# Part of the input loads of an attention and FFN kernel issued from ScalarE's queue

### What does this kernel compute?

```python
xn = _layernorm(x)
x = x + attn(xn, Wq, Wk, Wv, Wo, Wqp, Wkp, lambda_raw) + ffn(xn, w_gate, w_up, w_down)

# attn:
q, k, v = split(x @ Wq), split(x @ Wk), split(x @ Wv)
q_amp, k_amp = _amp_norm(q), _amp_norm(k)               # softplus, then divided by its rms
q_phi, k_phi = pi * tanh(split(x @ Wqp)), pi * tanh(split(x @ Wkp))
scores = q @ k.T * scale + lam * (q_cos @ k_cos.T + q_sin @ k_sin.T) * scale   # q_cos = q_amp * cos(q_phi), ...
out = (softmax(causal(scores)) @ v) @ Wo
# ffn:
out = (silu(x @ wg.T) * (x @ wu.T)) @ wd.T              # weights are int32 / 127
```

### What does the change do?

The second half of x (tiles 2 and 3), Wq, Wk and Wv are issued by ScalarE on its own queue, in that order, in front of its table load. SyncE issues the first half of x, then Wqp, lambda, Wkp and Wo. Before, SyncE issued both halves of x, Wqp, Wv, Wq, Wk, lambda, Wkp, Wo. GpSimd's loads are as they were (the "f" entries of the list are cast on the way and issued there).

```diff
+SCALAR_LOADS = (0, 1, 4)
@@ block.sync
-            for n in range(2):
-                sp.dma_start(x_in[:, 2 * n:2 * n + 2], x_rows[:, 2 * n:2 * n + 2]).then_inc(x_loaded[n], 16)
+            sp.dma_start(x_in[:, 0:2], x_rows[:, 0:2]).then_inc(x_loaded[0], 16)
             for token in LOADS.split():
                 what, n = token[0], int(token[1:])
-                if what == "w":
+                if what == "w" and n in SCALAR_LOADS:
+                    continue
+                elif what == "w":
                     sp.dma_start(raw[n] if n < 5 else w_o[:], (wq, wk, wqp, wkp, wv, wo)[n]).then_inc(w_loaded[n], 16)
@@ block.scalar
         def _(act):
+            act.dma_start(x_in[:, 2:4], x.rearrange("(p i) d -> p i d", i=NT)[:, 2:4]).then_inc(x_loaded[1], 16)
+            for n in SCALAR_LOADS:
+                act.dma_start(raw[n] if n < 5 else w_o[:], (wq, wk, wqp, wkp, wv, wo)[n]).then_inc(w_loaded[n], 16)
             act.preload_act_table_set(EXP_SET)
```

### What did one profiled run look like?

The page is one execution under the profiler, slowest core; times in us unless marked ns, Lnnn a source line. Parts: engine busy times, 40 slices in busy tenths (PEclk is TensorE's granted clock), DMA queues, the critical chain, the costliest instruction groups (busy, mean ns, idle before and its releaser), DMA issues.

```text
span 92.1 us, 2423 instructions; the slowest of 8 cores (91.2 to 92.1 us)
## 1 busy us (share of the span) xinstructions
PE 85.2 (93%) x973; PEld 50.2 (55%) x973; DVE 64.0 (70%) x105; ACT 58.2 (63%) x83; POOL 35.7 (39%) x40
## 2 busy tenths in 40 slices
PE   5998999899999999999999999999999999999900
PEld 3785654584424544443445474573579646589900
DVE  2869889919999999998899856598577004471330
ACT  5011999990789999789669977993596265700000
POOL 5894000075897105999491796630000000000000
PEclk9999999999999999999999999999999999999996
DMA  1689999665005100337310056160000000000050
GB/s 49 203 214 311 224 200 147 139 237 170 4 0 190 37 7 2 114 117 280 128 52 7 0 172 229 63 231 0 7 0 2 7 0 0 0 7 0 26 188 28
DMA packets 5509, 8.73 MB, mean 95 GB/s; under 512 B 744, under 2 KB 2296, under 8 KB 5496
## 3 DMA queue, kind: packets, MB, share of 16 engines
q1 hardware_dynamic: 5064, 7.36, 23.9%
q0 software_dynamic: 432, 1.18, 8.1%
HBM read 4.46 MB, written 0.52 MB: 54 GB/s over the span
## 4 chain that ended last, share of the span: by engine, by line
PE 54%; ACT 20%; POOL 6%; issue 6%; DVE 5%; DMA 3%; ACTq 0%; POOLq 0%; DVEq 0%
PE ps_m L966 14%; PE ps_ot L984 10%; PE ps_w L804 6%; PE ps_w L812 6%; PE ps_w L860 5%; PE ps_w L906 4%; DMA x_in<-in_x 3%; PE ps_m L826 2%; PE ps_w L923 2%; ACT feat_c L524 2%; POOL amp_work L295 2%; ACT feat_t L514 2%; ACT amp_work L463 2%; PE ps_m L923 2%; DVE stats L604 2%
## 5 line engine op out<-in xcount | busy, mean ns | idle before, releaser
L555 ACT ACTIVATE probs<-ps_m 128x1024 f32<-128x1024 f32 x20 | 19.6, 1020 | 8.3 <-PE ps_m L826 8.1
L679 DVE TENSOR_REDUCE row_max<-ps_m 128x2 f32<-128x1024 f32 (+2 forms) x14 | 12.3, 908 | 0.2 <-PE ps_m L826 0.2
L966 PE MATMUL ps_m<-stacks 64*128 64x512 f16 (+3 forms) x128 | 12.1, 298 | 0.1
L837 PE MATMUL ps_ot<-still 128*128 128x256 bf16 x68 | 10.6, 315 | 1.1 <-POOL still L381 1.1
L679 DVE TENSOR_REDUCE row_max<-ps_w 128x2 f32<-128x768 f32 (+2 forms) x10 | 7.6, 794 | 4.3 <-PE ps_w L826 4.3
L984 PE MATMUL ps_ot<-probs,v_all 128*32 128x512 f32 (+3 forms) x128 | 10.1, 438 | 0.0
L837 PEld LDWEIGHTS ps_ot<-still 128*128 128x128 bf16 x68 | 7.3, 113 | 3.3 <-POOL still L381 1.1
L804 PE MATMUL ps_w<-x_hi,w_f 128*128 128x512 f16 x32 | 8.9, 380 | 0.1
L698 DVE STREAM_TRANSPOSE w_f<-ps_ot 128x512 f32<-128x512 f32 x4 | 2.8, 708 | 8.3 <-PE ps_ot L984 8.3
L966 PE MATMUL ps_m<-strips 64*128 64x512 f16 (+3 forms) x64 | 7.6, 296 | 0.0
L966 PEld LDWEIGHTS ps_m<-stacks 64*128 64x128 f16 x128 | 4.6, 94 | 3.1 <-issue 1.4
(11 more groups left out here) (130 smaller groups left out, 188.1 us busy)
## 6 DMA issues: line engine op xcount, KB each, us to landing
stacks<-cs_part SPq DMA_DIRECT2D x8, 256.0 KB, 2.5
stacks<-dot_part SPq DMA_DIRECT2D x4, 256.0 KB, 2.4
stacks<-cs_part SPq DMA_DIRECT2D x8, 128.0 KB, 2.1
x_in<-in_x SPq DMA_DIRECT2D x2, 256.0 KB, 3.2
strips<-dot_part SPq DMA_DIRECT2D x4, 128.0 KB, 2.6
out<-x_in SPq DMA_DIRECT2D x2, 256.0 KB, 2.8
w_gu<-in_w_gate POOLq DMA_DIRECT2D x1, 384.0 KB, 9.2
w_d<-in_w_down POOLq DMA_DIRECT2D x1, 384.0 KB, 11.1
```

Source lines behind the costliest of these rows:

```text
L555: act.activation(probs[:, q, f], m_banks(s), ACT.Exp, scale=SCORE).then_inc(exp_done, 1)
L679: ins = dve.tensor_reduce(row_max[:, j, q, qt, f % 2::2], m_banks(s)[:, :, c0:c1], AX_X, ALU.max)
L837: pe.matmul(ps_o[:, half * S // 2:(half + 1) * S // 2], still[:, 0:P], still[:], start=True, stop=True)
L966: pe.matmul(banks[:, bank, col:col + width], v[:, KEY, kt * P:(kt + 1) * P], v[:, QRY, kt * P:S], start=(half == 0 and n < 2), stop=False)
```

### How fast was the old version?

| what | value |
|---|---|
| median time, three runs | 94.10 us |
| profiled execution: its own time | 93.97 us |
| profiled execution: span of the slowest core | 92.1 us (others 91.2 to 91.9) |
| TensorE matmul busy | 85.2 us (93% of the span) |
| VectorE / ScalarE / GpSimd busy | 64.0 / 58.2 / 35.7 us |
| granted TensorE clock of the core | 0.992 of full speed |
| share of x's load in the chain that ended last | 3% |
| ScalarE's table load, first of three | 1.28 us |

### What was expected?

The prediction took x to set the end of the kernel's head. Terms: 0 from the weights, 0 from the second half, 0 to +0.1 from the first, so 94.1 us; it predicted 94.15 us, 93.8 to 94.6.

### Did it help?

The kernel now needs 1.3% more time.

With the change the kernel is slower: the ratio to the kernel before is 1.0132, with a 95% interval from 1.0089 to 1.0176, that is 1.2 us of 94.14 us. That is under 2%, but clear of the noise. The median over six executions is 96.50 us (94.87 to 96.95) against 94.14 us (93.98 to 94.50) in six of the kernel before. The three executions behind the ratio took 94.87, 94.99 and 96.19 us; in the last one core has a span of 94.3 us at a clock of 1.000, so the loss can be larger than in the profiled execution without any fall of the clock.

What follows compares the result with a forecast made beforehand.

Steps and rivals of the forecast that it cites:

- Issuing the second half 0.4 us earlier gives nothing: At the kernel's head: x's second half had landed by the third statistics, about 4.6 us, so earlier issue gains 0.
- The first half lands up to 0.7 us later, which costs 0 to 0.1 us: At the head: both halves of x share the DMA engines, first up to 0.7 us later, costing 0 to +0.1 us.
- 0.95 us of lateness is hidden behind GpSimd's fill: First xn tile, 1.355 us against 0.400: VectorE held by GpSimd's fill until 7.96 us, hiding some 0.95 us of lateness.
- The weights crowd the first half: Strongest way to slower: Wqp and Wq at about 1.2 us make it 1.4 us late, 0.95 hidden, total 94.6 us.
- The weights give nothing: ScalarE's roundings: Wq landed at 9.5 us, ScalarE came to it at 10.10 us behind transposed x; gain 0.
- The table load has 1.8 us to spare: ScalarE's head: four transfers take 1.7 us, so its table load ends at 3.8 us, well before 5.61; no cost.

### Why was the prediction wrong?

It forecast 94.15 us within 93.8 to 94.6 us, with no change as the likeliest case. The ratio measured is 1.0132 (1.0089 to 1.0176), and the median of all executions is 96.5 us. The main cause: the first half of x has lost its head start. Before, it was alone for 0.45 us, then x's second half and the weights followed it on the same queue; now the second half starts beside it on another queue, and weights follow on both at 1.18 us, while it is under way. It was in at 3.5 to 4.8 us on all cores before and at 4.1 to 6.6 us after, and a core on which it came at 6.6 us had its first transpose at 10.04 instead of 8.3 us and a span of 93.1 us, where the cores with x at 4.1 to 4.5 us had 91.2 to 91.7 us. The kernel's time is that of its slowest core. The step that failed is thus the forecast's term of 0 to 0.1 us for the later first half.

Point by point:

- "Issuing the second half 0.4 us earlier gives nothing": right. On four cores it did land a little earlier, at 4.2 to 4.6 us, but their first transposes still began at 8.29 to 8.38 us, where seven of the eight cores before had 8.27 to 8.36 us; on the others it landed at 5.7 to 6.7 us, where it had been 4.5 to 6.0 us.
- "The first half lands up to 0.7 us later, which costs 0 to 0.1 us": this is the step that failed. It was later by 0.3 us on core 0, 2.6 us on core 1 and 2.5 us on core 2, and the kernel lost 1.2 us. The 0.7 us was read from one core's trace, where the statistics ran through without a second wait, and taken as a bound for all. On five of the eight cores of that same profiled execution VectorE waited again for the second half, until 5.0 to 6.0 us. In the changed kernel the two halves landed within 0.2 us of each other on all eight cores, so the first half now waits for what the second half always waited for, and on three cores, at 6.29 to 6.62 us, for more than that.
- "0.95 us of lateness is hidden behind GpSimd's fill" of a constant tile, during which VectorE's normalising is held up: the mechanism fits, the size was one core's again. With x at 4.23 us the four xn tiles took 2.08 us beside the fill; with x at 6.62 us, behind it, 1.38 us. But in the kernel before they took 2.32 us only on core 0 and 2.34 us on core 7, 1.87 us on core 1, and 1.40 and 1.38 us on cores 3 and 6, where nothing was left to hide behind. On core 1 the end of the statistics moved by 2.2 us and the transposes by 1.7 us: 0.5 us was hidden. No run took the fill away.
- "The weights crowd the first half" was named only as the strongest way to slower, 1.4 us late and 94.6 us. This is what happened, and it was larger. With the weights on ScalarE's queue and x serial on SyncE's the kernel took 97.5 to 97.7 us, ratio 1.0378, with x in at up to 7.14 us; with the second half of x moved and the weights left on SyncE's queue behind the first, ratio 1.0063, and a median of 95.53 us against 94.04 us over all its executions, half of which had a core with a fallen clock. With both halves together and no weight issued before they were in, no core had x later than 5.08 us.
- "The weights give nothing": right for Wq, and one was missed. Wv, the last of ScalarE's issues, landed at 14.0 instead of 8.0 us on core 1, and ScalarE waited 0.51 us for it there. On the two slowest cores the chain that ended last therefore begins with Wv and not with x. It is still the small part: a later step of ScalarE stood 6.46 us behind the first transpose there and 6.29 us on a core that had x late and Wv in time, so Wv cost some 0.2 us of that core's 1.9 us.
- "The table load has 1.8 us to spare": right; it ended at 4.28 us on core 1, half a microsecond later than forecast, and ScalarE then waited 4.05 us more. With the load put ahead of the weights in the program it ran from 1.17 us and the weights were issued as before, at 1.20 us; the kernel took 95.4 to 96.5 us, so an early load brings nothing back.
- Not thought of: TensorE fills its wait with 42 zero matmuls and no more. Where they ran out 2.45 us before the transposes, in that same kernel with the early table load, the granted clock was 0.50 from about 11 to 14 us, and the span 94.4 us against 92.4 us on a core that got x 0.3 us sooner but whose zeros lasted until 0.80 us before. The three slowest executions of the changed kernel have such a core (94.9 to 95.1 us, mean clock 0.972 to 0.982); no trace of them is at hand, so that it is the same event is likely, not shown. With 16 more zeros in the changed kernel two executions took 94.99 and 95.23 us with no clock under 0.991, but a third had a core at 0.982.

The Trainium skill's page "DMA: Bandwidth & Descriptors", section "Issuing engines are not separate DMA queues", says that transfers started by different engines run on the same 16 DMA engines and interleave, and that starting them from several engines saves only the time of issue. The traces agree: the two halves on two queues landed at 6.55 and 6.74 us, together, and what the change saved, 0.4 us of issue, bought nothing. The Trainium skill's same page, section "Queues, rings and completion order", says that each DMA engine goes round its queues packet by packet. The landings fit that: Wq, started on one queue beside x on the other, took 6.6 us to x's 6.4 us on the core where x was latest (7.14 us).

What stays open: why x takes until 6.6 us on some cores and 4.2 us on others. The record shows a pattern. In the changed kernel one core of each pair, 0 or 1, 2 or 3, 4 or 5, 6 or 7, is late, and the same holds, by 0.95 to 2.4 us, for all 24 pairs in the traced executions of six kernels in which weights were issued beside x. The late core also starts slowly: from 2 to 3 us the late ones moved 84 to 186 GB/s in these traces, the others 201 to 338. Here are core 0 (x at 4.22 us) and core 1 (x at 6.62 us) of the changed kernel; each line has the stretch in us, its length, the busy us of PE, PEld, DVE, ACT and POOL, then the granted clock, the busy share of the DMA engines and GB/s:

```profile
2.00:3.00 1.00, 1.00 (x6) 0.69 (x5) 0.78 (x3) 0.37 (x1) 0.83 (x3) 1.00 0.85 293
```

```profile
2.00:3.00 1.00, 1.00 (x6) 0.69 (x5) 0.97 (x3) 0.00 (x0) 0.84 (x3) 1.00 0.54 109
3.00:4.00 1.00, 1.00 (x6) 0.74 (x5) 0.58 (x1) 1.00 (x1) 0.86 (x3) 1.00 1.10 322
4.00:5.00 1.00, 1.00 (x7) 0.69 (x6) 0.00 (x0) 0.28 (x1) 1.00 (x2) 1.00 1.66 248
5.00:6.00 1.00, 1.00 (x7) 0.69 (x6) 0.00 (x0) 0.00 (x0) 1.00 (x3) 1.00 0.28 74
```

The slow start is in the kernel before too (182 against 342 GB/s on cores 1 and 0 from 2 to 3 us), but there every core had its first half in by 4.78 us. It is also there with both halves together and no weight beside them (100 to 182 against 311 to 344 GB/s), and the cores of a pair then differ by 0.17 to 0.54 us only. So it takes the weights beside x to make the difference large. What the two cores of a pair share, or why one starts behind the other, no run tests. The last line shows a second thing: with part of x still out, core 1's engines moved only 74 GB/s from 5 to 6 us. The kernel before has such a lull too, 84 GB/s from 4 to 5 us on core 0, but there the first half was already in. With the weights read from each core's own data x was still late, up to 5.98 us, so the eight cores' reading of the same addresses is not the whole reason.

### What carries over to other kernels?

The transfer that the first work waits for should start alone: here a second queue brought nothing in sooner, it put more transfers beside the first one, and 1.3% was lost to save 0.4 us of issue. A trace of one core says how long a load takes there, not how long it can take: before an early load is touched, read its landing on all cores, and price the change by the latest. Where TensorE is kept busy through a wait by a fixed number of dummy matmuls, a longer wait can cost twice: once for the wait, and again for the lower clock behind it, as on the core with 2.45 us; more dummy matmuls are not free either, as they held up a core whose data was early until 10.18 us. And an instruction moved in the program must be looked up in the trace: the first of three loads put behind a 1.28 us table load was still issued 0.03 us after the start of that load.

### What was not expected of the hardware?

The first half of x, the same 256 KB by the same queue at the same 0.74 us, was in anywhere from 4.1 to 6.6 us on the eight cores of one execution, where it had been 3.5 to 4.8 us, and the late cores were one of each pair. A weight of 256 KB issued at 6.2 us, after three FFN weights of 384 KB each on GpSimd's queue and two of 256 KB on its own, took 14.1 us. And 42 equal zero matmuls took from 6.15 to 7.6 us on the cores of one execution, all at full granted clock, which moves by 1.4 us the time at which TensorE runs out of them.
